# The second batch of a local attention moved among the next layer's projections, and a value block moved behind the first scores

### What does this kernel compute?

```python
def _L1_xattn_ref(q, c_t, W_a, W_p, V_p):            # "local": q is the context, c_t the normed x
    hid = jnp.tanh(jnp.einsum('btc,pc->btp', c_t, W_p))
    p_t = Sq * jax.nn.sigmoid(jnp.einsum('btp,op->bto', hid, V_p))
    win_low = p_t.astype(jnp.int32) - WINDOW_LENGTH
    window = jnp.clip(win_low + jnp.arange(2 * WINDOW_LENGTH), 0, Sq - 1)
    qw = jnp.take_along_axis(q[:, None, :, :], window[:, :, :, None], axis=2)
    scores = jnp.einsum('btwq,cq,btc->btw', qw, W_a, c_t)
    gauss = jnp.exp(-jnp.square(window - p_t) / (2.0 * STAN_DEV ** 2))
    a_t = jax.nn.softmax(scores, axis=-1) * gauss
    return jnp.einsum('btw,btwq->btq', a_t, qw)

def forward(x, ...):                                  # the feed-forward part
    light = light_attn(x, ...)                        # layernorm, 8 heads, windows of 64 and their neighbours
    sq, iq = route(x, rt_q, NQ, ...)                  # s = x . rt, 50 rounds of coordinate descent, top 256
    skv, ikv = route(x, rt_kv, NKV, ...)              # the same, top 512
    routed_out = heavy_attn(x[iq], x[ikv], skv, ...) * sq    # rmsnorm, 256 queries on 512 keys and a null key
    out = jnp.broadcast_to(null_q, x.shape).at[batch_idx, iq].set(routed_out)
    return light + out
```

### What does the change do?

In local, the second batch (counts, masked scores, Gaussian, exponentials, transposes, products, updates) leaves its place and becomes a function per engine that light calls. DVE calls it after light's eight normed tiles, with the token scores of the first half put between its steps; their products go to free tiles of hall. ACT does its parts after projections 0, 3 and 5, and takes the second deviations after projection 7; PE turns and weighs the batch between projections 5 and 6. RT["scale"] is made per half, so that GpSimd may scale the first half earlier. In heavy, the value block 1 goes from ahead of the null scores to behind the second scores, on PE and on DVE; the wait for all value blocks moves to the first weighing.

```diff
@@ -1075,12 +1075,15 @@
                 project_x(n)
-            for g in range(CG):
+            def batch(g):
                 pe.wait_ge(sem("a_ready"), g + 1 + done("C", "a_ready"))
...
                 weigh(g, 1)
+
+            batch(0)
+            return lambda: batch(1)
 
@@ -1132,10 +1135,17 @@
             take_aT(0, 1)
-            gauss(1)
-            exps(1)
-            take_aT(1, 0)
-            take_aT(1, 1)
+
+            def late(g):
+                if g == 0:
+                    gauss(1)
+                elif g == 3:
+                    exps(1)
+                elif g == 5:
+                    take_aT(1, 0)
+                    take_aT(1, 1)
+
+            return late
 
@@ -1168,10 +1178,12 @@
 
+            def counted(g):
+                dve.wait_ge(sem("C_gauss_ready"), 2 * (g + 1))
+                link(ve.tensor_tensor(CW["dist"][:, g], CW["dist"][:, g], CW["count"], ALU.mult))
+
             def weights(g):
                 e, a = CW["e"][:, g], CW["dist"][:, g]
-                dve.wait_ge(sem("C_gauss_ready"), 2 * (g + 1))
-                link(ve.tensor_tensor(a, a, CW["count"], ALU.mult))
                 dve.wait_ge(sem("C_e_ready"), g + 1)
@@ -1204,16 +1216,27 @@
             shifted(0)
+            counted(0)
             weights(0)
             row_scale(0)
-            counts(1)
-            shifted(1)
-            weights(1)
             for r in range(2):
...
                     update(0, r, k)
-            row_scale(1)
-            return lambda j: update(1, j // 4, j % 4)
+
+            def late(token_scores):
+                counts(1)
+                shifted(1)
+                token_scores(slice(0, 4))
+                counted(1)
+                token_scores(slice(4, 6))
+                weights(1)
+                row_scale(1)
+                token_scores(slice(6, HT))
+                for r in range(2):
+                    for k in range(4):
+                        update(1, r, k)
+
+            return late
 
@@ -1763,7 +1786,7 @@
 
-        def light_dve(dve, update_local):
+        def light_dve(dve, local_late):
             link, ve = chain_dve.link, nc.vector
@@ -1800,12 +1823,13 @@
 
-            def token_scores():
-                for t in range(NT):
+            def token_scores(tiles):
+                for t in range(tiles.start, tiles.stop):
                     if t >= 2:
...
                     for k, rt in enumerate(("rtq", "rtkv")):
-                        ve.scalar_tensor_tensor(out=LW["junk"][:, t % 2, k, :], in0=x[:, t, :], scalar=mean[:, t, :], in1=r[rt],
+                        product = hall[:, HT + t % 2 * 2 + k, :] if t < HT else LW["junk"][:, t % 2, k, :]
+                        ve.scalar_tensor_tensor(out=product, in0=x[:, t, :], scalar=mean[:, t, :], in1=r[rt],
                                                 op0=ALU.subtract, op1=ALU.mult,
@@ -1813,12 +1837,15 @@
                 ve.tensor_tensor(s, s, DEV[:, 0:1, :].to_broadcast([P, 2, NT]), ALU.mult).then_inc(sem("D_h_read"), 1)
-                norm = RT["ssq"]
-                link(ve.tensor_tensor(norm, DEV[:, 2, :], DEV[:, 0, :], ALU.mult))
+
+            def value_scales(b):
+                tiles = slice(b * HT, (b + 1) * HT)
+                norm = RT["ssq"][:, tiles]
+                link(ve.tensor_tensor(norm, DEV[:, 2, tiles], DEV[:, 0, tiles], ALU.mult))
                 link(ve.tensor_scalar(norm, norm, 1e-12, None, ALU.max))
                 link(ve.reciprocal(norm, norm))
-                link(ve.tensor_tensor(norm, norm, DEV[:, 0, :], ALU.mult))
-                ve.tensor_scalar(RT["scale"], norm, float(D) ** 0.5, None, ALU.mult).then_inc(sem("D_scale"), 1)
+                link(ve.tensor_tensor(norm, norm, DEV[:, 0, tiles], ALU.mult))
+                ve.tensor_scalar(RT["scale"][:, tiles], norm, float(D) ** 0.5, None, ALU.mult).then_inc(sem("D_scale"), 1)
 
@@ -2058,22 +2085,23 @@
                 if b == 0:
+                    dve.wait_ge(sem("x_new"), HT + done("C", "x_new"))
                     deviations(0)
...
                             blocked_row()
-                        if i % 2:
-                            update_local(i // 2)
-                    for j in range(HT // 2, HT):
-                        update_local(j)
+                    value_scales(0)
+                    dve.wait_ge(sem("G_bias_out"), 16 * HT)
+                    local_late(token_scores)
                     chain_dve.settle()
...
                     deviations(1)
-                    token_scores()
+                    value_scales(1)
+                    token_scores(slice(HT, NT))
                     row_scales()
@@ -2107,7 +2135,7 @@
 
-        def light_act(act):
+        def light_act(act, local_late):
             w = pk["D"]
@@ -2186,9 +2214,12 @@
                         take_x(i)
-                    take_deviations(1)
                 for g in range(NQK):
                     take_qk(b, g)
+                    if b == 0:
+                        local_late(g)
+                        if g == len(QK_BANK) + 1:
+                            take_deviations(1)
                     if b == 1 and g % 4 == 1:
@@ -2232,7 +2263,7 @@
 
-        def light_pe(pe):
+        def light_pe(pe, local_late):
             w = pk["D"]
@@ -2251,8 +2282,8 @@
                     pe.wait_ge(sem("D_x_light"), b * HT)
-                if b == 0 and QK_BANK[g % len(QK_BANK)] in (3, 7) and g < len(QK_BANK):
-                    pe.wait_ge(sem("x_new"), (HT + 4 if g == 2 else NT) + done("C", "x_new"))
+                if b == 0 and QK_BANK[g % len(QK_BANK)] in (3, 7) and g >= len(QK_BANK):
+                    pe.wait_ge(sem("x_new"), (HT + 4 if QK_BANK[g % len(QK_BANK)] == 3 else NT) + done("C", "x_new"))
                 if g >= len(QK_BANK):
@@ -2389,6 +2420,9 @@
                 for g in range(NQK):
+                    if b == 0 and g == len(QK_BANK):
+                        pe.wait_ge(sem("D_k_ready"), len(QK_BANK))
+                        local_late()
                     project_qk(b, g)
@@ -2413,9 +2447,10 @@
             gp = nc.gpsimd
-            pool.wait_ge(sem("D_scale"), 1)
             pool.wait_ge(sem("G_bias_out"), 16 * HT)
             for n in range(NT):
+                if n % HT == 0:
+                    pool.wait_ge(sem("D_scale"), n // HT + 1)
                 gp.tensor_scalar(hall[:, n, :], x[:, n, :], mean[:, n, :], RT["scale"][:, n:n + 1], ALU.subtract, ALU.mult
@@ -2445,8 +2480,9 @@
 
-            def take_v(b):
-                for k, bank in VH_BANK.items():
+            def take_v(b, blocks):
+                for k in blocks:
+                    bank = VH_BANK[k]
                     dve.wait_ge(sem("D_vh_ps"), b * KC + list(VH_BANK).index(k) + 1)
@@ -2503,10 +2539,11 @@
                     scatter(b - 1)
-                take_v(b)
+                take_v(b, (2, 3, 0))
                 take_null(b)
...
                 row_max(b, 1)
+                take_v(b, (1,))
                 for u in range(NHU):
@@ -2665,6 +2702,8 @@
                 pe.wait_ge(sem("D_soft"), n + 1)
+                if u == 0:
+                    pe.wait_ge(sem("D_vh"), nth(b, KC, KC - 1))
                 if u >= 2:
@@ -2716,11 +2755,11 @@
                 project_v(b, 0)
-                project_v(b, 1)
                 null_scores(b)
                 scores(b, 0)
-                pe.wait_ge(sem("D_vh"), nth(b, KC, KC - 1))
+                pe.wait_ge(sem("D_vh"), nth(b, KC, 1))
                 scores(b, 1)
+                project_v(b, 1)
                 for u in range(NHU):
```

More of the change, by code:

```diff
@@ L3226, in _ @@
             ffn_act(act)
-            local_act(act)
-            light_act(act)
+            local_late = local_act(act)
+            light_act(act, local_late)
             heavy_act(act)
@@ L3242, in _ @@
             ffn_pe(pe)
-            local_pe(pe)
-            light_pe(pe)
+            local_late = local_pe(pe)
+            light_pe(pe, local_late)
             heavy_pe(pe)
@@ L3264, in _ @@
             norm_dve(dve, "C1", B_LATE)
-            update_local = local_dve(dve)
-            light_dve(dve, update_local)
+            local_late = local_dve(dve)
+            light_dve(dve, local_late)
             dve.wait_ge(sem("D_x_light"), NT)
```

### What does the profiler show before the change?

The page is one execution under the profiler, slowest core; times in us unless marked ns, Lnnn a source line. Parts: engine busy times, 40 slices in busy tenths (PEclk is TensorE's granted clock), DMA queues, the critical chain, the costliest instruction groups (busy, mean ns, idle before and its releaser), DMA issues.

```text
span 1193.6 us, 20152 instructions
## 1 busy us (share of the span) xinstructions
PE 1011.7 (85%) x7349; PEld 766.2 (64%) x7349; DVE 781.7 (65%) x2101; ACT 521.5 (44%) x1279; POOL 455.5 (38%) x436
## 2 busy tenths in 40 slices
PE   4888799997898999999999999999899839999500
PEld 3666588886346654775665788888666727888400
DVE  5999944348848877972746676354899674654533
ACT  3577433334337734862625321332567563344100
POOL 0489833410074401562000010000499606555776
PEclk9899999998699999999999999999999958999855
DMA  9500055410020000001000380000123024555743
GB/s 286 234 1 2 22 148 162 133 44 1 1 71 2 2 1 19 2 15 41 1 1 1 89 253 1 1 1 1 44 103 111 2 72 141 164 163 155 185 128 114
DMA packets 59447, 87.02 MB, mean 73 GB/s; under 512 B 21315, under 2 KB 50749, under 8 KB 56541
## 3 DMA queue, kind: packets, MB, share of 16 engines
q1 hardware_dynamic: 51917, 65.48, 17.2%
q0 software_dynamic: 7440, 20.33, 6.3%
HBM read 59.03 MB, written 26.76 MB: 72 GB/s over the span
## 4 chain that ended last, share of the span: by engine, by line
PE 51%; issue 16%; DVE 16%; POOL 11%; ACT 4%; DMA 1%; SPq 0%; POOLq 0%; DVEq 0%
PE ps L1533 5%; PE ps L2861 5%; POOL pack_F L3117 5%; PE ps L2265 5%; PE ps L936 5%; PE ps L923 4%; PE ps L2875 2%; PE ps L2276 2%; DVE work L725 2%; PE ps L408 1%; PE ps L2343 1%; POOL work L622 1%; PE ps L2295 1%; PE ps L2853 1%; PE ps L2309 1%
## 5 line engine op out<-in xcount | busy, mean ns | idle before, releaser
L2208 POOL TENSOR_TENSOR work<-work 128x512 f32<-128x512 f32 x64 | 65.3, 1041 | 115.7 <-DVE work L2010 115.7
L3109 POOL DMA_INDIRECT dpack<-hall_rows,tile_idx x79 | 74.9, 949 | 86.4 <-DVE tile_idx L3018 38.8
L622 POOL TENSOR_TENSOR work<-work 128x624 f32<-128x624 f32 (+1 forms) x64 | 78.5, 1226 | 38.4 <-DVE work L726 37.4
L2861 PE MATMUL ps<-big,work 128*128 x316 | 83.4, 387 | 0.0
L2152 ACT ACTIVATE work<-ps,work 128x256 f32<-128x256 f32 x128 | 59.0, 476 | 26.0 <-DVE work L2005 26.0
L3117 POOL DMA_INDIRECT pack_F<-expert_rows,back_idx x64 | 62.3, 974 | 19.5 <-issue 19.5
L3022 DVE TENSOR_TENSOR work<-work,ps 128x128 f32<-128x128 f32 x79 | 22.9, 290 | 67.0 <-ACT work L2923 67.0
L1533 PE MATMUL ps<-work,pack_F 128*128 128x256 f32 x288 | 63.4, 379 | 0.7 <-ACT work L1595 0.7
L304 POOL TENSOR_TENSOR hall<-hall,mask_add 128x1232 f32<-128x1232 f32 x16 | 41.7, 2628 | 57.4 <-DMA hall<-in_fside 57.4
L530 ACT COPY work<-ps 128x640 f32<-128x640 f32 x64 | 44.3, 692 | 43.2 <-PE ps L408 42.7
L1533 PEld LDWEIGHTS ps<-work,pack_F 128*128 128x128 f32 x288 | 54.4, 190 | 8.1 <-ACT work L1595 0.9
(11 more groups left out here) (537 smaller groups left out, 2681.7 us busy)
## 6 DMA issues: line engine op xcount, KB each, us to landing
expert_rows<-work SPq DMA_DIRECT2D x39, 256.0 KB, 3.0
masked_bias<-hall SPq DMA_DIRECT2D x8, 1232.0 KB, 5.2
dpack<-masked_bias SPq DMA_DIRECT2D x8, 1232.0 KB, 5.4
hall<-in_fside SPq DMA_DIRECT2D x8, 616.0 KB, 7.4
dpack<-in_pack_D SPq DMA_DIRECT2D x1, 4115.0 KB, 17.2
big<-in_w SPq DMA_DIRECT2D x4, 1024.0 KB, 11.5
big<-in_pack_B SPq DMA_DIRECT2D x1, 2052.0 KB, 11.4
pack_F<-in_pack_F SPq DMA_DIRECT2D x1, 2052.0 KB, 23.8
```

Of the source, the lines that this page charges most:

```text
L622: gp.tensor_tensor(p, p, A["rs"][:, k % 2, :].rearrange("p (h o) -> p h o", o=1).to_broadcast([P, HPC, SK[L]]), ALU.mult).then_inc(s("pn_r ...
L2208: nc.gpsimd.tensor_tensor(LW["p"][:, u, heads, :], LW["p"][:, u, heads, :], LW["rs"][:, u, heads].rearrange("p (h o) -> p h o", o=1).to_br ...
L2861: mm = nc.tensor.matmul(ps[:, GU_B[j % 2], 0:2 * INTER], MW["xT"][:, j % 2, c * P:(c + 1) * P], big[:, bass.ds(at + c * 2 * INTER, 2 * INT ...
L3109: gp.indirect_dma_start(out=fetched(j), out_offset=None, in_=hall_rows[:, :], in_offset=bass.IndirectOffsetOnAxis(ap=tile_idx[:, j:j + 1], ...
```

### What were the times without the change?

| | before |
| --- | --- |
| time, median of 3 runs | 1199.56 us |
| the profiled execution's own time | 1196.61 us |
| its span | 1193.6 us |
| PE busy | 1011.7 us (85%) |
| DVE busy | 781.7 us (65%) |
| ACT busy | 521.5 us (44%) |
| GpSimd busy | 455.5 us (38%) |
| mean granted clock | 0.935 |
| chain that ended last | PE 51%, issue 16%, DVE 16%, POOL 11%, ACT 4% |

### Did it help?

Faster: a run takes 0.95% less time than it did.

The kernel after takes 1187.80 us in the median of 5 runs (1186.71 to 1189.22), against 1199.56 us before, also 5 runs. The ratio is 0.9905, with a 95% interval of 0.9885 to 0.9926: 11.4 us less, between 8.9 and 13.8.

The account below looks back on a forecast made before the run. Around the change DVE was taken to bound the kernel until 300.99 us, then PE in the 16 projections. 1199.6 - 5.0 (light) - 3.4 (heavy block) - 1.0 (clock) = 1190.2; with some waited off, 1191.0 us, range 1187.0 to 1196.5.

Parts of the forecast that it names:

- Light starts earlier: Local's end, DVE: first update 8.7 us earlier, second row scale gone from ahead of the deviations, 2.1; light starts 10.8 earlier.
- PE gives 5.8 us back: Light's projections: second batch's transposes and weighing ahead of the seventh cost PE 5.8 us, leaving light 5.0 gained.
- The heavy block: Heavy, PE: a four-matmul value block, 1.7 to 1.8 us, moves into a 2.59 us gap once per batch: 3.4 us.
- The clock behind that gap: Heavy, behind PE's gap: clock was 0.66; a fuller PE may keep part of that, about 1 us over both batches.
- The way to a slower kernel: Light's projections: PE stands 3 to 5 us, low-clock restart costs about 5, heavy block moves nothing: 1203 us; slower: 0.04.

### Why was the prediction right?

The forecast was 1191.0 us, 8.6 us less than before, with a range of 1187.0 to 1196.5; 1187.8 us was measured, inside and near its low end. Local is the windowed cross attention of the second layer; light and heavy are the two attentions of its feed-forward part. The main cause of the gain is that two pieces of work were moved out of the path and into waits behind it: local's second batch, which had stood on DVE ahead of light's start, and a value block, which had stood on PE ahead of heavy's first scores. With local's part alone the kernel took 5.9 us less (3.2 to 8.5), with heavy's part alone 2.9 us less (0.6 to 5.1), together 11.4 (8.9 to 13.8); the traces give 4.5 and 5.0. Timed together with the experiments, the kernel before took 1198.3 us.

The steps, one by one; by the traces they add to 9.5 us where the forecast's added to 9.4, and that close a match is partly luck: light gave 0.5 us less than forecast, and the clock behind heavy's gap, which differs from one execution to the next, 0.5 more.

**Light starts earlier: 10.8 us forecast, 10.3 measured.** The forecast took the first update to start as soon as PE's first products stand, instead of behind the second batch's weights. In the trace it does: DVE waits 0.66 us for PE, and the update starts 8.3 us earlier (forecast 8.7); without the second row scale the deviations start 10.3 us earlier. Nothing else in light's start moved: from the first transposes of light to the first projection it is 7.79 us, before it was 7.80, though DVE no longer has updates between its normed tiles.

**PE gives 5.8 us back: forecast 5.8, measured 5.8.** The second batch on PE takes from the sixth projection's end to the seventh's start. The copies and DVE's chain each come a little late: PE stands 1.20 us ahead of the transposes, then 1.07, 0.23 and 3.72 us follow, 6.06 from the sixth projection's end to the seventh's start, since rows overlap a little. The projections beside it are some 0.3 us shorter than before; they ran at half clock for 4.7 us where it had been 5.7. From the first projection to the transpose behind the last it is 36.14 us instead of 30.37 (30.05 in the trace with heavy's part alone, so the term is good to some 0.3 us). Net 4.5 us instead of the forecast 5.0.

**The heavy block: forecast 3.4 us, measured 3.44.** In both halves the first softmax transposes come 1.72 us earlier, since the four matmuls ran in a gap where PE waited 2.59 us for the row maximum and the exponentials. Put alone into the kernel before, the shift shows the same 1.72 us per half.

**The clock behind that gap: forecast about 1 us, traced 1.5, in the times not seen.** Before, PE ran for 5 us at 0.66 of full speed on average behind each gap, that is partly at 1.2 GHz instead of 2.4. Four matmuls in the gap whose product nobody reads, with nothing moved, held the clock at 1.00 and shortened heavy by 1.54 us in the trace, but the kernel took 1199.1 us against 1198.3. With local's part alone the gap of 2.59 us was followed by full clock in one half and by half clock in the other, in one execution. So half clock may follow such a gap or not: it did in three of four halves with the open gap, and in none of eight where the gap was filled to 0.68 us. The trace before had it in both halves. The Trainium skill, in "TensorE: Matmul & The Clock Gate", section "What's actually happening", says that the number of matmuls at low clock at a kernel's start differs from run to run of one kernel. The two halves with local's part alone show a like scatter behind a gap in the middle of a kernel, of which that sentence does not speak.

**The way to a slower kernel.** It wanted DVE's weights 3 to 5 us late and a restart at low clock. PE did wait for DVE's weights, but 1.20 us, and the clock stayed at 1.00 through the insertion. The forecast counted these weights as ready 12.8 us after the first projection's start and PE as there at 13.5; PE was through with six projections at 12.92, and the transposes began at 14.12. DVE's lateness is the smaller part of that: with the scales made late, where GpSimd is silent and DVE quicker, they began at 13.89, and what PE waited for last was ACT's copy of the sixth projection. How near the slower kernel was: DVE finished its row scales at 335.87, and PE took the scores' transpose at 336.71, 0.84 us later, where before it was 11.95 us later (330.15 and 342.10). The change has used that slack up to under 1 us.

**The scales per half** were left out of the sum. With them made late, as before the change, the windows' first transposes wait for GpSimd and come 0.8 us later, heavy 1.1 us later, and the kernel took 1186.1 us, the same within the interval. They are neither the cause of the gain nor needed for most of it.

**What stays open.** The terms of the trace add to 9.2 us, with 0.25 us lost in light's windows between the two places, and the times say 11.4 (8.9 to 13.8). They agree within the interval, but the centre is not explained, nor is why local's part alone measured above and heavy's part alone below its trace. The record shows one thing that must blur both. The times of the kernel before, in the round of the experiments, go with the mean granted clock of the execution: nine executions with 0.933 or more have a median of 1194.3 us, thirteen with 0.929 to 0.932 one of 1199.1. Heavy's part alone has the same two groups, six with 1192.2 and four with 1195.8. The profiled execution before, at 0.935, belongs to the quicker group, and the five timed runs set against the kernel after, 1198.3 to 1203.8 us, lie where the other does, so part of the 11.4 us may be that difference and not the change; how much is not shown. In the kernels with local's part the mean cannot tell such groups apart, since that part alone shortens the half clock around light's start from 27 to 17 us.

From the last scatter of heavy to the end, in code that no kernel here changed, the six traces took 524.1 to 530.5 us. The order is that of the granted clock just behind heavy, from 660 to 750 us: 1.00 in the three traces with 524.1, 525.5 and 525.8 us, 0.98 with 527.2, and 0.94 in the two with 530.4 and 530.5.

### What carries over to other kernels?

When two independent batches feed one consumer, find what the consumer needs first, and put the other batch's chain into the stretch where its engine waits; then subtract what it costs the engine that bounds that stretch, since here 5.8 of 10.3 us went back. A block of matmuls that nobody needs yet belongs in the wait behind the first scores: here its full length, 1.72 us a time, was gained. Before adding more to the same stretch, count the slack that is left on the filled engine, here under 1 us of 12.

### What did the runs show that was not expected?

One and the same idle gap of PE, 2.59 us, was followed by a granted clock of 1.00 in one half of heavy and of 0.50 in the other, within one execution; and a stretch of 3 us behind heavy ran at 0.50 in the trace after and at 1.00 in the trace before, with the same instructions. From 660 to 750 us the six traces differ likewise; three of them (before, after, heavy's part alone; stretch, length, PE busy, granted clock, DMA share, GB/s):

```profile
660.00:750.00 90.00, 83.83 (x536) 1.00 0.39 114
660.00:750.00 90.00, 84.40 (x503) 0.98 0.39 114
660.00:750.00 90.00, 84.61 (x486) 0.94 0.38 114
```

The last of them took 530.4 us from the last scatter to the end, the first 525.8. The span of heavy's part alone is therefore only 1.9 us under that of the kernel before, though heavy itself is 5.0 us shorter in it. A single pair of traces gives or takes up to 5 us that belong to neither kernel, so a change is read stage by stage and not from the two spans.

GpSimd's scalings and DVE's token scores slow each other when both run: up to 1.52 instead of 1.21 us for a scaling, and 0.60 to 0.69 instead of 0.48 us for every third token score. The Trainium skill, in "GPSIMD Engine Reference", section "Key points", says that GpSimd shares its SBUF interfaces with VectorE and contends with DVE instructions in a 2-port perf mode or with two SBUF inputs; the trace agrees for the token scores, which read x and a row. DVE's tensor_tensor on 616 elements, with two inputs in SBUF as well, stayed at 0.80 us beside GpSimd as without it, so the rule is not the whole of it. DVE's tensor_scalar on 624 elements went from 0.48 to 0.73 us; whether it ran in a 2-port mode no run here shows.
